# Two expert layers: where the turned gates and the last chunk's route stand in the queues

**Profiler page.** One profiled execution on the slowest core, in us unless ns is written; L12 is line 12 of the kernel. 1 busy time (PEld: TensorE's weight loads), 2 busy tenths in 40 slices (PEclk: granted clock), 3 DMA queues, 4 the chain that ended last, 5 costly groups with the idle time before them and its releaser, 6 DMA issues.

```text
span 566.8 us, 6085 instructions
## 1 busy us (share of the span) xinstructions
PE 484.1 (85%) x1850; PEld 298.7 (53%) x1850; DVE 389.2 (69%) x709; ACT 268.4 (47%) x443; POOL 116.8 (21%) x171
## 2 busy tenths in 40 slices
PE   5564779778779989989799999799998899499997
PEld 3422535344446644546444444335466687388896
DVE  1989987856575742257738969767869858766674
ACT  5988695758665522042331232202234476355553
POOL 3000000000010000000000001877005545355564
PEclk9696699989799999899999999979999999799999
DMA  8860000000000010000000000421022212123240
GB/s 295 287 196 2 0 0 0 1 1 0 1 0 2 2 49 1 0 1 1 1 0 1 9 19 1 120 83 44 14 82 64 64 62 75 38 88 63 46 92 17
DMA packets 23641, 25.81 MB, mean 46 GB/s; under 512 B 2565, under 2 KB 18960, under 8 KB 23604
## 3 DMA queue, kind: packets, MB, share of 16 engines
q1 hardware_dynamic: 23604, 25.36, 15.5%
HBM read 24.61 MB, written 0.74 MB: 45 GB/s over the span
## 4 chain that ended last, share of the span: by engine, by line
PE 51%; DVE 27%; ACT 11%; issue 8%; DMA 1%; DVEq 0%; SPq 0%; POOLq 0%; POOL 0%; ACTq 0%
PE bank L1276 9%; PE bank L942 6%; PE bank L944 5%; PE bank L943 5%; PE bank L1106 4%; PE bank L1224 3%; DVE pr_ring L1871 3%; PE bank L1075 3%; PE bank L1265 2%; DVE adjT L1884 2%; DVE y_units L1428 2%; DVE hr_ring L1687 2%; DVE y_units L1417 2%; DVE t_units L1423 1%; ACT hr_ring L789 1%
## 5 line engine op out<-in xcount | busy, mean ns | idle before, releaser
L1276 PE MATMUL bank<-pr_ring,hW 128*128 128x512 f32 (+3 forms) x198 | 95.2, 566 | 6.7 <-DVE pr_ring L1871 6.1
L1871 DVE SCALAR_TENSOR_TENSOR pr_ring<-adjT,regR,bank 128x512 f32<-128x512 f32 (+3 forms) x99 | 64.7, 680 | 30.8 <-PE bank L1265 29.2
L1884 DVE TENSOR_TENSOR adjT<-bank,adjT 128x512 f32<-128x512 f32 (+1 forms) x66 | 41.3, 626 | 31.6 <-ACT bank L891 31.5
L891 ACT ACTIVATE bank<-bank 128x512 f32<-128x512 f32 (+1 forms) x66 | 35.0, 531 | 42.8 <-PE bank L944 42.7
L1276 PEld LDWEIGHTS bank<-pr_ring,hW 128*128 128x128 f32 (+1 forms) x198 | 35.0, 194 | 36.8 <-DVE pr_ring L1871 18.7
L942 PE MATMUL bank<-z3hi,w13hi 128*128 128x512 f32 (+4 forms) x132 | 50.7, 384 | 2.4 <-DVE adjT L1884 2.4
L971 PE MATMUL bank<-y_units,msg 128*128 128x512 f32 (+3 forms) x66 | 33.1, 630 | 21.6 <-DVE y_units L1438 21.6
L944 PE MATMUL bank<-z3hi,w13lo 128*128 128x512 f32 (+4 forms) x132 | 48.8, 369 | 0.0
L943 PE MATMUL bank<-z3lo,w13hi 128*128 128x512 f32 (+4 forms) x132 | 48.7, 369 | 0.0
L603 POOL TENSOR_TENSOR prr_ring<-adjT,adjTr 128x512 fp32r<-128x512 f32 (+4 forms) x34 | 36.2, 1065 | 54.4 <-ACT adjTr L880 50.0
L1075 PE MATMUL bank<-hr_ring,W2s 128*128 128x512 f32 (+1 forms) x96 | 47.1, 579 | 0.0
(11 more groups left out here) (268 smaller groups left out, 1016.9 us busy)
## 6 DMA issues: line engine op xcount, KB each, us to landing
adjT<-rows SPq DMA_DIRECT2D x16, 256.0 KB, 3.4
stage<-in_w SPq DMA_DIRECT2D x8, 341.0 KB, 3.0
adjT<-in_adjT SPq DMA_DIRECT2D x1, 2560.0 KB
adjT<-in_adjT SPq DMA_DIRECT2D x1, 1650.0 KB
adjT<-in_adjT SPq DMA_DIRECT2D x3, 512.0 KB, 6.3
adjT<-rows SPq DMA_DIRECT2D x8, 165.0 KB, 4.1
adjT<-in_adjT SPq DMA_DIRECT2D x1, 1024.0 KB
W1f<-in_W SPq DMA_DIRECT2D x1, 1024.0 KB, 11.7
```

The costliest lines, as they stand in the source:

```text
L1276: nc.tensor.matmul(B_ACC[:, 0:w], hW[0:r, j, k * P:(k + 1) * P], ring[0:r, 0:w], start=(k == 0 and j == 0), stop=(k == K - 1 and j == T - ...
L1871: nc.vector.scalar_tensor_tensor(out=pr_ring[0:r, 4 + p % R_RING, 0:w], in0=adjT[0:r, j, cols(c)], scalar=g_col[0:r, j, k:k + 1], in1=B_F[ ...
L1884: nc.vector.tensor_tensor(halves(sg, w), halves(B_H1[h_bank(q)][0:r, 0:w], w), gate_buf(n)[0:r, :, :], ALU.mult).then_inc(s["s_gated"], 1)
```

**Starting point.**

| what | value |
|---|---|
| median of 3 runs | 566.87 us |
| the profiled execution, its own time | 569.56 us |
| its span in the profile | 566.8 us |
| PE busy | 484.1 us (85%) |
| DVE busy | 389.2 us (69%) |
| ACT busy | 268.4 us (47%) |
| POOL busy | 116.8 us (21%) |
| slice 35 of 40 (482 to 496 us), PE busy / granted clock | 4 tenths / 7 tenths |

**Computes.**

```python
x = x + weights(adj) @ (ln(x) @ W + B)            # weights from adj, elementwise
z = ln(x)                                         # first expert layer
g = softmax over the top 2 of (z @ Wg + bg + bias), 0 for the other experts
x = x + sum_e g[:, e] * (relu(z @ W1[e] + b1[e]) @ W2[e] + b2[e])     # 8 experts, 256 hidden
x = x + signed graph attention, 3 heads, with two GRU cells, on ln(x) and adj
z = ln(x)                                         # second expert layer
p = softmax(z @ router_w.T); g = top 2 of p, divided by their sum, 0 for the others
x = x + sum_e g[:, e] * ((silu(z @ w1[e].T) * (z @ w3[e].T)) @ w2[e].T)  # 8 experts, 341 hidden
```

**Modification.** In the first layer the product that spreads an expert's gates over the partitions (`gate`) is issued after the second tile's projection for the first expert of each chunk, and `turn` moves one tile later on TensorE. In the second layer the last chunk's mean, variance and, mostly, its route move to later tiles on all three engines. The arithmetic is the same.

```diff
 PE0 = {
-    0: [("turn", 0)], 1: [("v",)], ...
+    1: [("turn", 0), ("v",)], ...
-    ... 15: [("logits", 1)], 16: [("turn", 1)], ...
+    ... 15: [("logits", 1)], 17: [("turn", 1)], ...
-    ... 32: [("turn", 2), ("htok", 0)], 33: [("hw", 0)], ...
+    ... 32: [("htok", 0)], 33: [("turn", 2), ("hw", 0)], ...
-PE1 = {0: [("gates", 1, 2)], 1: [("mid", 1, 2)], 9: [("turn", C + 1)], 10: [("mean", 3, 2)], 15: [("var", 3, 2)],
-       21: [("logits", C + 2)], 29: [("turn", C + 2)]}
-ACT1 = {0: [("gates", 1, 2)], 1: [("new", 1, 2)], 13: [("center", 3, 2)], 16: [("table",), ("var", 3, 2)],
-        23: [("table",), ("rank", C + 2)]}
-DVE1 = {0: [("mid", 1, 2)], 1: [("blend", 1, 2)], 2: [("add", 1, 2)], 5: [("ranks", C + 1)], 6: [("weights", C + 1)],
-        9: [("turn", C + 1)], 11: [("center", 3, 2)], 18: [("scale", 3, 2)], 20: [("scores", C + 2)], 23: [("shares", C + 2)],
-        24: [("ranks", C + 2)], 25: [("weights", C + 2)], 28: [("turn", C + 2)]}
+PE1 = {0: [("gates", 1, 2)], 1: [("mid", 1, 2)], 9: [("turn", C + 1)], 12: [("mean", 3, 2)], 16: [("var", 3, 2)],
+       28: [("logits", C + 2)], 36: [("turn", C + 2)]}
+ACT1 = {0: [("gates", 1, 2)], 1: [("new", 1, 2)], 14: [("center", 3, 2)], 17: [("table",), ("var", 3, 2)],
+        30: [("table",), ("rank", C + 2)]}
+DVE1 = {0: [("mid", 1, 2)], 1: [("blend", 1, 2)], 2: [("add", 1, 2)], 5: [("ranks", C + 1)], 7: [("weights", C + 1)],
+        9: [("turn", C + 1)], 13: [("center", 3, 2)], 18: [("scale", 3, 2)], 29: [("scores", C + 2)], 31: [("shares", C + 2)],
+        32: [("ranks", C + 2)], 34: [("weights", C + 2)], 37: [("turn", C + 2)]}
...
+            def gate(q):
+
+                c, e = q // (E * M0), q // M0 % E
+                w = width(c)
+                at(pe, "gt_set", c + 1)
+                at(pe, "h_gated", (q // M0 - 1) * M0)
+                nc.tensor.matmul(B_GATE[q // M0 % 2][:, 0:w], sel16[:, e:e + 1].to_broadcast([P, P]), GT0[:, c % 2, 0:w],
+                                 start=True, stop=True).then_inc(s["gate_ps"], 1)
...
                 for task in PE0.get(q, []):
                     side(task)
-                if m == 0:
-                    at(pe, "gt_set", c + 1)
-                    at(pe, "h_gated", (q // M0 - 1) * M0)
-                    nc.tensor.matmul(B_GATE[q // M0 % 2][:, 0:w], sel16[:, e:e + 1].to_broadcast([P, P]), GT0[:, c % 2, 0:w],
-                                     start=True, stop=True).then_inc(s["gate_ps"], 1)
+                if e == 0 and m == 1:
+                    gate(q - 1)
+                elif e and m == 0:
+                    gate(q)
                 if q >= LAG0:
                     down(q - LAG0)
```

More of the change, by code:

```diff
@@ L95 @@
 PE0 = {
-    0: [("turn", 0)], 1: [("v",)], 3: [("unit", 6)], 4: [("unit", 7)], 6: [("unit", 8)], 7: [("unit", 9)], 11: [("unit", 10), ("unit", 11)],
-    12: [("mean", 1, 1)], 13: [("var", 1, 1)], 15: [("logits", 1)], 16: [("turn", 1)], 18: [("unit", 12)], 19: [("mean", 2, 0)],
+    1: [("turn", 0), ("v",)], 3: [("unit", 6)], 4: [("unit", 7)], 6: [("unit", 8)], 7: [("unit", 9)], 11: [("unit", 10), ("unit", 11)],
+    12: [("mean", 1, 1)], 13: [("var", 1, 1)], 15: [("logits", 1)], 17: [("turn", 1)], 18: [("unit", 12)], 19: [("mean", 2, 0)],
     20: [("var", 2, 0), ("unit", 13)], 22: [("unit", 14)], 23: [("unit", 15)], 24: [("unit", 16), ("unit", 17)], 26: [("mean", 1, 2)],
-    28: [("var", 1, 2)], 30: [("logits", 2)], 32: [("turn", 2), ("htok", 0)], 33: [("hw", 0)], 34: [("hw", 1)], 35: [("hw", 2)], 36: [("hw", 3)],
+    28: [("var", 1, 2)], 30: [("logits", 2)], 32: [("htok", 0)], 33: [("turn", 2), ("hw", 0)], 34: [("hw", 1)], 35: [("hw", 2)], 36: [("hw", 3)],
     37: [("mean", 2, 1)], 38: [("var", 2, 1)], 41: [("htok", 1)], 42: [("hw", 4)], 43: [("hw", 5)], 45: [("hw", 6)], 46: [("hw", 7)]}
```

**After the run.** The edit saved 2.5% of the run time.

The kernel takes 554.54 us (median of 4 runs, 552.39 to 556.78) against 567.43 us (median of 4, 566.86 to 568.57) before: the ratio is 0.9749, with a 95% interval of 0.971 to 0.9788. That is 12.9 us less. The profiled execution took 556.78 us, with a span of 554.0 us (566.8 us before).

A forecast was written before the change was run, and what follows sets the result against it. Where the change acts, TensorE was taken to set the pace, executing in program order, so its idle time counts. Terms 2.5+1.7+6 = 10.2 us off 566.87 gave about 557 us, range 552.5 to 562.5.

The forecast's parts named there:

- the one for the first layer: First expert layer: next tile's products and a down product fill TensorE's idle time ahead of the turn, 2.5 us in all.
- the one for the mean's move: Second expert layer: moving the mean product from tile 10 to 12 removes a 1.68 us wait on the turned gates.
- the one for the last chunk's route: Second expert layer: with the route at tiles 28 to 37 the first chunk's add comes in time, 7.5+1.5-3 = 6 us.
- the term: Second expert layer, after the 7.47 us wait: the clock is low for some products, about 1.5 us more.
- The forecast's 3 us of waiting that would stay: Second expert layer: the moved route still costs VectorE some 7 us, TensorE is at most three tiles ahead, about 3 us stays.
- 1.5 us each for the second and third chunk: First expert layer: idle TensorE time filled by moved products, 1.5 us at the second chunk and 1.5 us at the third.
- The forecast's reason: First expert layer: later waits on VectorE's cutoffs may take back part of the filled idle time, leaving 2.5 us in all.
- The strongest way to a slower kernel that was named: Last chunk's turn two tiles behind its weights, gate rows later: TensorE waits over 10 us more, 569 us; slower 0.03.

**Why the prediction was right in sum and wrong in two of its parts.**

The forecast was 557 us (10.2 us less), with a range of 552.5 to 562.5 us; 554.54 us was measured, 12.9 us less. The direction and the cause of the largest gain held. Of the three terms, the one for the first layer was too small (2.5 us, where the order alone gave some 4 us and the traces 7.8 us), the one for the mean's move had the wrong sign, and the one for the last chunk's route was about right.

**Main cause: a short operation queued behind a long route.** TensorE stood 7.47 us in the second layer because its down product needed the residual add of the finished chunk, and VectorE had that add behind the last chunk's ranks and weights, two parts of its route to the experts. With only these two put two tiles later, so that the add went first, the wait fell to 2.53 us, and the time from a short wait at 472 us, some 18 us ahead of the long one ending, to the end of the kernel fell from 94.01 to 87.77 us; with the whole change that is 87.75 us. The kernel with these two moved took 564.75 us, beside 569.35 us for the kernel before in the same set of runs (ratio 0.9915, 0.9879 to 0.9952). The forecast had 6 us for this; measured were 6.3 us against the trace of before, and 6.6 to 8.0 us against the four other traces that had the long wait. The distance among these goes with the low clock that followed the wait: in the 9.4 us behind it the granted clock was 0.84 and 0.85 where the time to the end was 94.01 and 94.34 us, and 0.67 to 0.68 in the three executions where it was 95.50 to 95.74 us, while the run with only the add moved forward and the changed kernel kept 1.00. At 0.84 that is 1.5 us (0.16 x 9.4), which was the term; at 0.68 it is 3.0 us. Moving the whole route to tiles 28 to 37 took the other 2.53 us away and put 1.99 us at the last chunk's turn, the transposing of its gates, in their place; in these traces it gave nothing over the two tiles. The forecast's 3 us of waiting that would stay came as those 1.99 us.

**The first layer brought more than 2.5 us: 7.8 us between the traces, some 4 us of it by the order.** The forecast counted 1.5 us each for the second and third chunk and then took 0.5 us off, since later waits on VectorE would swallow part. With the first layer's part alone the kernel took 559.97 us beside the same 569.35 us, at a ratio of 0.9862 (0.9767 to 0.9958). From the first chunk's logits to the logits behind the attention the two traces with the new order took 353.00 and 351.55 us (mean 352.3), and the other six, with the old order, the copies, or only the first chunk reordered, 358.63 to 361.19 us (mean 360.0). Two steps failed:

- In the second and third chunk nothing was swallowed. For the third chunk the stretch from its logits to the variance after it fell from 20.12 to 18.35 us between traces at full granted clock in both, that is 1.8 us where 1.5 us was counted. For the second chunk, from its mean to the third's logits, the shortest with the old order was 62.68 us, and the new one took 60.26 and 60.88 us: 1.8 to 2.4 us where 1.5 us was counted. The wait on VectorE's cutoffs (its part of the first graph layer's weights) late in that stretch was still 4.49 us, but it ended 43.70 us behind the start of the stretch in place of 46.18 us; over all traces that is 43.47 and 43.70 us with the new order and 46.16 to 46.29 us with the old, 2.5 to 2.8 us less. What held TensorE there moved up with its tiles. The granted clock of the stretch was 0.89 in all eight traces, so it is not that the low clock got shorter there. The forecast's reason did hold in the first chunk, for which it had no term: with that chunk alone reordered the wait before its turn fell from 3.22 to 1.94 us, but the product that waits for the cutoffs behind it still began 25.18 us after the chunk's logits, as before, with a wait of 2.11 in place of 1.75 us.
- The clock had no term here. Where the third chunk's wait was 2.3 us, the granted clock dipped behind it in four traces of five (21.5 us in place of 20.1 us for the stretch, at a mean clock of 0.92); it did not with the copies, where the wait was 1.84 us, nor with the new order, where it is 0.55 us, in either of two. In the first chunk five traces with the old order or with that chunk alone reordered took 46.0 to 46.2 us, with the low clock behind a wait of 2.2 us; one with the old order took 44.35 us without it. Both traces of the whole new order took 44.3 us: there the low clock fell one wait earlier, and the next wait, 0.53 in place of 2.21 us, made room for it. TensorE's order in this chunk is the same in them as with the first chunk alone reordered, which gave no time (568.83 beside 568.87 us), so these 1.8 us are not the edit's. Of the 7.8 us, some 4 us is then useful work in idle time, and the rest the clock and other scatter between executions; how much of the rest the change brings on the average, two traces can't settle.

Keeping TensorE busy in these waits was not the gain in itself. With copies of the next tile's three products ahead of each turn the kernel took 567.21 us beside 569.35 us (ratio 0.9976, 0.9925 to 1.0027). The idle time fell from 3.66 to 2.96 us, but from the second chunk's mean to the end of the wait for the cutoffs it still took 46.29 us, and for the third chunk's stretch 20.12 us, as the old order at full clock, where the new order took 43.5 to 43.7 and 18.35 us: what counts is that the products are ones that need not be done later. Whether copies save 1.5 us by way of the clock, this interval leaves open.

Executions of one and the same order differ by up to 2.6 us up to the logits behind the attention (358.63 to 361.19 us in four), and most of it is where the low clock falls differently. This has its like in the Trainium skill, "TensorE: Matmul & The Clock Gate", Part 1, which calls the number of products at the low clock, at a kernel's start, variable between runs of the same kernel. The traces here agree: 3.43 against 1.98 us for the same four products after the same wait of 2.21 us.

**The mean's move brought nothing where 1.7 us was forecast.** The forecast removed a wait of 1.68 us by moving the product behind it to a later tile. That wait did go. But the forecast did not read the rest of the edit: the gates, which the turn ahead of the mean needs, also moved one tile later on VectorE. With the mean, the variance and these gates moved alone the kernel took 568.28 us beside 568.87 us (ratio 0.9977, 0.9942 to 1.0013), the turn now waited 1.47 us, a later tile 0.70 us in place of 0.39 us, and the stretch took 42.79 us against 42.48 us. In the whole change it took 43.58 us, with 0.90 and 1.53 us of waiting, and a granted clock of 0.96 in that stretch, and with the second layer's part alone 42.78 us at full clock: the order costs 0.3 us, and the other 0.8 us go with the clock. One wait for VectorE had been exchanged for others.

That the sum came out near is in part luck: the miss in the first layer (5 us too little between the traces) and the one at the mean (2.0 to 2.8 us too much, 1.7 us plus the 0.3 to 1.1 us that the stretch grew) have opposite signs. The last route came at or above its term. The strongest way to a slower kernel that was named, the turn two tiles behind its weights, did show, but as 1.99 us in all; the third chunk's first tile had no wait.

**What to carry to other kernels.**

Where a releasing operation (an add, a copy) is short and another engine's next step hangs on it, look at what stands ahead of it in its own queue: two tiles' distance from the long chain was worth 6.2 us here between two traces, and 4.8 us (2.7 to 6.9 us) in the kernel's time. Useful work belongs between the request for a small serial result and its use, and a wait taken away this way is worth its idle time plus the low-clock stretch that may follow it. When an operation moves away from a wait, check that nothing ahead of it, which the same engine also needs, was moved later as well.

**What the runs showed of the hardware that was not expected.**

After the same wait TensorE's clock may or may not fall to the lower of its two levels, 1.2 in place of 2.4 GHz, from one execution to the next: after 2.3 us in four of five traces, after 7.5 us in all five. So a comparison of two single traces can be off by some 1.5 us for each such place.

One small VectorE step of the ranks took 1.25 us in one trace and 0.36 us in another. The timelines of before, VectorE first and GpSimd under it:

```profile
484.47 1.25 DVE L1490 TENSOR_TENSOR regR<-regR,tri 128x192 f32<-128x192 f32 x1
```

```profile
484.41 1.09 POOL L603 TENSOR_TENSOR prr_ring<-adjT,adjTr 128x512 fp32r<-128x512 f32 x1 [0.58 <-ACT adjTr L880]
```

It began 0.06 us after a GpSimd subtraction and ended 0.2 us after it; with the add ahead of the ranks it fell between two of them:

```profile
490.02 0.36 DVE L1490 TENSOR_TENSOR regR<-regR,tri 128x192 f32<-128x192 f32 x1
```

By the Trainium skill, "SBUF — State Buffer", section "Who interferes with whom", a VectorE instruction with two inputs in SBUF contends with a GpSimd instruction that reads SBUF. These rows agree, but no run here isolated it.
